# Another order for VectorE's row statistics and for GpSimd's row splits, constants and slopes

**Trace summary.** How to read it: one execution, slowest core, us unless ns; L and a number is a source line. 1 busy time by engine, 2 the same in 40 slices (tenths; PEclk the granted TensorE clock), 3 DMA queues, 4 the chain that set the end, 5 groups by cost and what they waited for, 6 DMA issues and landing times.

```text
span 567.9 us, 12105 instructions
## 1 busy us (share of the span) xinstructions
PE 495.2 (87%) x4159; PEld 300.7 (53%) x4159; DVE 442.0 (78%) x872; ACT 347.0 (61%) x656; POOL 335.8 (59%) x531
## 2 busy tenths in 40 slices
PE   1889998668887997997988897899979899999994
PEld 1446565333333553553543453455534588999993
DVE  7987748998999889989989989979723356666663
ACT  4456564145765776766667575667678456666662
POOL 6896351223643556555547556588636337777776
PEclk9999999988998999999999998999999999999998
DMA  8888988832323245443443343358487675556631
GB/s 261 277 193 229 317 274 271 294 93 67 110 81 103 89 143 147 122 138 108 124 133 96 111 121 97 106 162 258 163 265 220 192 125 146 136 136 142 145 103 37
DMA packets 99059, 89.95 MB, mean 158 GB/s; under 512 B 38907, under 2 KB 87035, under 8 KB 98991
## 3 DMA queue, kind: packets, MB, share of 16 engines
q1 hardware_dynamic: 86120, 63.71, 39.7%
q0 software_dynamic: 7488, 19.17, 11.9%
q10 hardware_dynamic: 5392, 6.31, 3.6%
HBM read 42.39 MB, written 37.95 MB: 141 GB/s over the span
## 4 chain that ended last, share of the span: by engine, by line
PE 38%; DVE 31%; issue 11%; POOL 11%; ACT 5%; DMA 3%; SPq 1%; POOLq 0%; DVEq 0%; ACTq 0%
DVE mx L964 13%; PE ps L1227 7%; PE ps L1342 6%; PE ps L1328 5%; PE ps L1258 4%; DVE mx L959 3%; PE ps L1357 3%; POOL out_dram L721 3%; PE ps L1485 3%; PE ps L1255 2%; PE ps L1475 2%; PE ps L1320 2%; DVE rec_wide L1018 2%; POOL yn L653 1%; POOL pr_all L715 1%
## 5 line engine op out<-in xcount | busy, mean ns | idle before, releaser
L833 ACT ACTIVATE pr_all<-ps 128x512 f32<-128x512 f32 x320 | 181.9, 599 | 107.2 <-PE ps L1328 105.2
L964 DVE TENSOR_REDUCE mx<-ps 128x2 f32<-128x768 f32 (+1 forms) x192 | 155.8, 859 | 9.9 <-PE ps L1258 9.0
L1328 PE MATMUL ps<-qs,ks 128*128 128x512 f16 (+2 forms) x448 | 114.2, 325 | 1.6
L1258 PE MATMUL ps<-ks,qs 128*128 128x384 f16 (+3 forms) x512 | 112.2, 304 | 0.0
L1255 PE MATMUL ps<-maxmask,idb 128*128 128x256 bf16 (+1 forms) x320 | 81.9, 256 | 32.5 <-DVE mx L964 18.6
L687 POOL TENSOR_SCALAR_AFFINE_SELECT pr_all<-pr_all 128x384 f32<-128x384 f32 x96 | 48.5, 530 | 93.8 <-ACT pr_all L833 93.8
L1342 PE MATMUL ps<-pr_all,vt 128*17 128x512 f32 (+3 forms) x1024 | 83.8, 446 | 1.4 <-ACT ysb L813 1.4
L1328 PEld LDWEIGHTS ps<-qs,ks 128*128 128x128 f16 x448 | 40.6, 99 | 53.4 <-ACT pr_all L833 31.4
L1255 PEld LDWEIGHTS ps<-maxmask,idb 128*128 128x128 bf16 x320 | 31.0, 98 | 60.4 <-DVE mx L964 26.5
L1258 PEld LDWEIGHTS ps<-ks,qs 128*128 128x128 f16 x512 | 50.6, 99 | 15.5 <-issue 1.7
L1485 PE MATMUL ps<-vt,pr_all 128*128 x312 | 57.5, 273 | 1.5 <-DVE pr_all L1191 1.5
(11 more groups left out here) (193 smaller groups left out, 924.6 us busy)
## 6 DMA issues: line engine op xcount, KB each, us to landing
qs<-q_parts SPq DMA_DIRECT2D x64, 100.0 KB
ks<-k_parts SPq DMA_DIRECT2D x64, 96.0 KB
sorted_rows<-ecmp POOLq DMA_DIRECT2D x10, 516.0 KB, 7.1
k_parts<-pr_all SPq DMA_DIRECT2D x16, 256.0 KB, 3.6
q_parts<-pr_all SPq DMA_DIRECT2D x16, 256.0 KB, 2.7
w_h<-in_L_ffn_W_dram SPq DMA_DIRECT2D x16, 256.0 KB, 3.2
w_l<-in_L_ffn_W_dram SPq DMA_DIRECT2D x16, 256.0 KB, 2.9
expert_parts<-w_low SPq DMA_DIRECT2D x32, 128.0 KB, 2.3
```

What stands on the lines that cost most here:

```text
L833: act.activation(dst, src, ACT.Exp, scale=SCORE).then_inc(exp_made, 1)
L964: last = dve.tensor_reduce(mx[:, n1 % 2, :, 2 * g + c, t], ps[:, 2 * (u % 2):2 * (u % 2) + 2, c0:c0 + w], AX, ALU.max)
L1258: last = pe.matmul(dst[:, c0:c0 + w], qs[:, p1, e, 2 * g + i, P * t:P * (t + 1)], ks[:, p1, 2 * g + i, 0:w], start=False, stop=True, skip_ ...
L1328: last = pe.matmul(out, ks[:, p, c, t * P:(t + 1) * P], rhs, start=not masked, stop=True, skip_group_check=True)
```

**Starting point.**

| what | value |
|---|---|
| median of 3 runs | 568.02 us (566.96 to 568.8) |
| the profiled execution's own time | 569.69 us |
| its span in the profile | 567.9 us |
| granted TensorE clock, mean | 0.981 |
| busy share over the span: PE, DVE, ACT, POOL | 87%, 78%, 61%, 59% |
| VectorE idle before line 915 (low half of the first row), for ScalarE's line 764 | 1.12 us |
| stretch that the change touches | about 9 to 57 us |

**Reference program.**

```python
xn = _layernorm(x, axis=-1)            # x: (8, 512, 256)
kqv = xn @ W_kqv + b_kqv               # 16 heads of 16
attn = softmax(q @ k.T / 4 + slopes * tril(j - i), causal mask)
x = x + (attn @ v) @ W_proj + b_proj + ffn(xn)   # ffn: 8 experts, gelu, gate by token
```

**Patch.** VectorE's `measure(1)` moves from behind the weight splits to right behind `normal_rows(0)`. On GpSimd `halves_of_rows(2)` moves ahead of the constants (lines 575 to 584) and of `constant_rows(0)`, and `halves_of_rows(3)` moves from behind `slope_rows(0)` to ahead of it. No operation is added or removed.

```diff
@@ GpSimd
             halves_of_rows(1)
-
-
+            halves_of_rows(2)
             mark(pool.iota(posi[K_POS, :], pattern=[[int(POS), S]], base=-MID * int(POS), channel_multiplier=0))
             mark(pool.tensor_copy(c_rows[K_POS, :], posi[K_POS, :]))
...
             constant_rows(0)
-            halves_of_rows(2)
             pool.wait_ge(sl_made, 1)
...
+            halves_of_rows(3)
             slope_rows(0)
-            halves_of_rows(3)
             constant_rows(1)
             halves_of_rows(4)
             slope_rows(1)
@@ VectorE
             measure(0)
             normal_rows(0)
+            measure(1)
             dve.wait_ge(x0_high, 1)
             dve.tensor_tensor(xnp[:, 0:TB, E:2 * E], xn, xnp[:, 0:TB, 0:E], ALU.subtract).then_inc(xw_made, 1)
...
                                      op0=ALU.mult, op1=ALU.subtract).then_inc(wl_made, 1)
-            measure(1)
```

**Estimate beforehand.** TensorE was taken to bound the first stage at 9.24 us per row, with the fifth turn 1.8 us late: 568.0 + 1.8, less 0.2, is 569.6 us, 568.1 to 571.2 in 8 of 10 cases.

**After the run.** The kernel now needs 0.90% more time.

| what | before | after |
|---|---|---|
| median | 567.47 us (565.44 to 570.23, 22 runs) | 572.83 us (568.94 to 576.86, 22 runs) |
| ratio to before | 1 | 1.0090, 95% interval 1.0067 to 1.0113 |
| profiled execution: own time, span | 569.69, 567.9 us | 573.15, 571.4 us |
| granted TensorE clock, mean | 0.981 | 0.983 |

The kernel became 0.9% slower, 5.1 us by the ratio. A ratio leaves out runs more than 1.5% above the fastest of their kernel; medians and ranges have them all.

What follows compares the result with a forecast made beforehand.

Steps and rivals of the forecast that it cites:

- The early statistics: VectorE, second row's statistics before the first row's low half: TensorE's first k and q about 0.7 us late, second turn unchanged.
- GpSimd's split of the third row gains 0.5 us: GpSimd, first stage: the third split starts perhaps 0.5 us sooner than at 30.09 and ends near 32.85.
- The constants and the four DMA issues: GpSimd, 7.7 us between third and fourth splits: fourth ready 11.0 us later, fifth 9.8 after; fifth turn 1.8 late.
- Nothing behind gives the delay back or adds to it: After the fifth turn: later rows have slack on GpSimd; the 1.8 us delay stays, save perhaps some tenths absorbed at stage's end.
- late splits: GpSimd's fourth and fifth splits: ready 11.0 and 9.8 us after the preceding one, while TensorE takes 9.24 per row.

**Why the prediction was wrong.**

The forecast was 569.6 us (568.1 to 571.2), 0.45 for slower by over 0.3%; measured were 572.83. It had the new order cost 1.8 us; by the ratio it costs 5.1. In the profiled pair 3.44 of 4.34 us arise in a stretch for which the forecast had no term.

**The main cause.** GpSimd spreads the constants with two bursts of four DMAs, 608 KB each, on the same DMA engines with which SyncE stores every row's k and q. The new order pushed the first burst from 27.49 to 37.16 us and the second from 41.37 to 46.93, so that both fall on the third row's stores. These end at 59.80 us instead of 55.40; the fifth row needs their buffers; ScalarE, which writes that row's k and q into them, waits three times (1.48, 0.82, 1.59 us), TensorE then idles 2.04 us because ScalarE comes late to v, and in the profiled execution its granted clock fell to 0.50 afterwards. From the fifth row's turn (TensorE's transposing of it) to the seventh's it took 21.92 us instead of 18.48: 3.44 of the 4.34 us by which the profiled pair differs at the stage's end. With each burst cut from 608 to 267 KB and every instruction left in its place, the third row's stores ended at 46.87 us, that stretch was back at 18.49 us, and the two orders differed by 2.5 us instead of 5.4. With only the second burst moved behind the split of the sixth row, the stretch took 18.48 us, but that burst then met the fifth row's stores, and the kernel still took 572.39 us. With the bursts put side by side in the old order of splits, and no split late, the stretch took 19.79 us and the kernel 1.6 us more.

The Trainium skill, "DMA: Bandwidth & Descriptors", section "Issuing engines are not separate DMA queues", says that DMAs of the scalar, sync and gpsimd engines run on the same 16 DMA engines and interleave. This case agrees: from 41 to 60 us GpSimd's queue took 44.7% of their span instead of 23.9%, and SyncE's fell from 47.1% to 19.4%.

**The early statistics (VectorE's mean and variance of the second row, moved ahead of the first row's low half): the first turn 0.7 us late, the second where it was.** The cost is right. From the start of VectorE's first statistics to TensorE's first turn it took 6.33 or 6.34 us in the four traces without early statistics and 7.06 or 7.07 in the four with them. What gives it back was read too narrowly: the forecast had only the third turn wait for GpSimd, but in the trace of before the second turn waited too, 0.72 us, and with early statistics that split is ready in time. In the profiled pair the first turn came 0.55 us late and the second 0.46. Where TensorE starts slowly (see the last section) no such wait stands there to be given back, in two of the four traces without early statistics. With the early statistics alone the ratio was 0.9997 (0.9965 to 1.003), no cost that shows.

**GpSimd's split of the third row gains 0.5 us.** Mis-sized: it started at 28.76 us instead of 30.09, and the third turn at 32.10 instead of 33.39, a gain of 1.29. VectorE reached the normalisation 0.54 us sooner, and the split now starts right behind it. Before, the data had lain ready from 29.24 until GpSimd had issued its burst, and this second part was not counted.

**The constants and the four DMA issues, now between the third and the fourth row's split.** Right in size: the fourth turn followed 10.96 us behind the third (forecast 11.0), the fifth 9.72 behind that (forecast 9.8). The fifth turn was forecast 1.8 us late and was 0.90 late, nearly all of the difference (0.79) being the better third turn.

**"Nothing behind gives the delay back or adds to it."** This is the step that failed, by 3.44 us. The sum followed GpSimd's and TensorE's instructions and took the bursts for their issue time, 2.5 us each. Their data, and what else was on the DMA engines then, were in no term. The trace of before held the warning: behind the bursts the second row's second store issue took 5.64 us and the third row's up to 3.89, against about 0.5 elsewhere. From SyncE's timeline of before:

```profile
32.28 5.64 SPq L366 DMA_DIRECT2D k_parts<-pr_all  x1
```

It cost nothing there, since each row met one burst and its buffers came free in time, but not by much: the third row's store issued at 50.74 us landed 6.5 us later, at 57.24, and ScalarE wrote its buffer at 58.73.

**What stays open.** The ratio gives 5.1 us and the profiled pair 4.34 at the stage's end. From there to the end of the span the traces of the eight kernels need 466.6 to 471.6 us, without an order by kernel, so the rest cannot be placed. With the smaller bursts 2.5 us between the two orders remain; the late splits show as 0.84 us in those two traces (from the second turn to the fifth), the early statistics as 0.72 at the first turn, and the rest is not explained. How much of the loss the bursts carry over many executions is known only roughly: the smaller ones took an estimated 3.0 us off it, with an interval of 0.6 to 5.4. Whether the clock falls after the stall in most executions of after is not shown: it fell in the one trace of after, and not in the traces of two other kernels, with 2.49 and 1.60 us of idle. Which of GpSimd's two moves does the harm was not tried by itself. Why a store's issue lengthens is seen only from outside.

**What to carry to other kernels.**

When an order of instructions is changed, the DMAs that move with it are moved too: note where each burst lands and which transfers of other queues it will meet, and follow those to the next reuse of their buffer. A store issue that lengthens from 0.5 to 4 us is that warning, even where no engine waits for it yet. Moving work ahead of a wait for data that is not there (7.64 us of idle here) only pushes everything behind it into a busier stretch, and a second move of the same burst can hit another consumer: with the second burst moved behind the sixth row's split, TensorE waited 2.29 us at the stage's end for a copy of slope rows.

**What the runs showed of the hardware.**

- Stores that SyncE issues mostly in 0.36 to 0.6 us without a burst took up to 5.95 us behind one, and SyncE issued nothing else meanwhile. The Trainium skill, "Perfetto Trace Analysis", section "DMA Instruction — HWDGE (DVE, Sync)", says that the profiled time of such an instruction is the wait for the generator and the making of descriptors, not the movement of data. The traces show that even that time stretches beside GpSimd's bursts. Full DMA engines alone do not do it: in before, with the bursts through, their share was 1.02 at 310 GB/s from 54 to 59 us, and the seven issues from 54.85 to 58.97 took 0.50 to 0.62 us.
- The bursts are slow for their bytes. In windows of after (us, granted clock, DMA share, GB/s):

```profile
39.00:44.00 5.00, 1.00 0.86 120
44.00:49.00 5.00, 1.00 0.59 117
49.00:54.00 5.00, 1.00 1.00 213
54.00:59.00 5.00, 1.00 0.75 152
59.00:64.00 5.00, 1.00 0.95 314
```

  The DMA engines were 86% busy at 120 GB/s beside the first burst (GpSimd's queue 75.4%) and 95% busy at 314 when the bursts were nearly through (4.5%). Each DMA of a burst writes 1 KB pieces to 2 to 11 partitions.
- TensorE's start differs between executions: a 128x512 matmul took 0.63 us at first and 0.38 later, and the change came after two groups of three matmuls in before, three in after and four in after with the smaller bursts; a slow group costs about 0.6 us more. The eight groups of the first row's k and q took 6.47 to 8.03 us over the eight traces. The windows give a granted clock of 1.00 for this stretch, so the matmuls' own length is the row to read. The Trainium skill, "TensorE: Matmul & The Clock Gate", section "What's actually happening", likewise says that the number of slow matmuls at a kernel's start differs from run to run of the same kernel.
- Idle time alone did not decide whether the clock fell: after 2.04 us of it in after the granted clock was 0.50; after 2.49 us with GpSimd's new order alone, and after 1.60 us with both bursts together, it stayed at 1.00.
